# Moving GpSimd's copy of row numbers ahead of its write-backs in an attention edge stage

**Trace summary.** One profiled execution on the slowest core, in us unless ns is written; L12 is line 12 of the kernel. 1 busy time (PEld: TensorE's weight loads), 2 busy tenths in 40 slices (PEclk: granted clock), 3 DMA queues, 4 the chain that ended last, 5 costly groups with the idle time before them and its releaser, 6 DMA issues. The chain is left out here.

```text
span 25830.9 us, 415044 instructions
## 1 busy us (share of the span) xinstructions
PE 18580.6 (72%) x99738; PEld 14218.8 (55%) x99738; DVE 17464.0 (68%) x45106; ACT 10144.8 (39%) x31430; POOL 12427.8 (48%) x13048
## 2 busy tenths in 40 slices
PE   3555556666677788878877787836777897777799
PEld 2333322222466676667666676725555786555588
DVE  3555578888566676666666676785666787666688
ACT  1211134444255555555555565513333222333322
POOL 3555556566344455555544455516666103666400
PEclk8666678888788898888888898858888998888899
DMA  2444445555722233333322233341111101111200
GB/s 87 125 125 125 125 109 111 111 111 109 204 88 87 87 97 93 90 91 90 94 88 87 87 100 91 95 116 52 52 52 52 21 6 36 52 52 52 44 6 6
DMA packets 1798610, 2131.88 MB, mean 83 GB/s; under 512 B 621200, under 2 KB 1473328, under 8 KB 1797904
## 3 DMA queue, kind: packets, MB, share of 16 engines
q0 software_dynamic: 567456, 1314.26, 18.6%
q1 hardware_dynamic: 1231088, 816.86, 12.1%
HBM read 1518.49 MB, written 611.44 MB: 82 GB/s over the span
## 5 line engine op out<-in xcount | busy, mean ns | idle before, releaser
L1624 PE MATMUL e_sums<-e_feat,e_same 128*128 128x272 f32 x13824 | 3899.8, 449 | 1679.6 <-DVE e_feat L1680 1532.2
L1606 POOL DMA_INDIRECT e_rows<-x,e_take x3456 | 3494.1, 1011 | 2031.6 <-issue 1972.0
L1624 PEld LDWEIGHTS e_sums<-e_feat,e_same 128*128 128x128 f32 x13824 | 2982.8, 220 | 2596.3 <-issue 1769.3
L1073 POOL DMA_INDIRECT comb<-e_crow,e_at x1620 | 1673.3, 1033 | 3404.1 <-DVE e_crow L1362 2705.0
L629 PE MATMUL e_sums<-e_feat,e_same 128*128 128x480 f32 x3456 | 1950.5, 720 | 1324.1 <-DVE e_feat L697 1186.5
L1689 DVE TENSOR_TENSOR acc<-acc,e_sums 128x544 f32 x1728 | 1240.7, 718 | 2074.4 <-remote 962.4
L613 POOL DMA_INDIRECT e_rows<-table,e_take x1728 | 1928.3, 1116 | 1309.6 <-issue 1260.1
L1200 ACT ACTIVATE e_m<-e_th,e_yt 128x64 f32<-128x64 f32 x6480 | 2309.4, 432 | 0.0
L327 POOL DMA_INDIRECT pay_rows<-order_stage,order_put x1620 | 1570.0, 969 | 1277.6 <-DVE order_put L537 701.2
L629 PEld LDWEIGHTS e_sums<-e_feat,e_same 128*128 128x128 f32 x3456 | 796.7, 242 | 2478.1 <-issue 2385.9
L1642 ACT ACTIVATE e_feat<-e_rows 128x640 f32<-128x640 f32 x864 | 632.4, 732 | 3861.3 <-PE e_sums L1624 1716.0
(11 more groups left out here) (322 smaller groups left out, 46419.2 us busy)
## 6 DMA issues: line engine op xcount, KB each, us to landing
e_pay<-pay_rows SPq DMA_DIRECT2D x432, 470.0 KB
order_keys<-key_row SPq DMA_DIRECT2D x810, 128.0 KB
e_keys<-key_row SPq DMA_DIRECT2D x810, 128.0 KB
comb<-n_comb SPq DMA_DIRECT2D x600, 164.0 KB, 2.0
e_rows<-x,e_take POOLq DMA_INDIRECT x3456
order_feat<-in_attr_T SPq DMA_DIRECT2D x810, 64.0 KB
e_basis<-in_attr_T SPq DMA_DIRECT2D x1620, 32.0 KB
e_comps<-in_attr_T SPq DMA_DIRECT2D x1620, 32.0 KB
```

The costliest lines, as they stand in the source:

```text
L1073: pool.indirect_dma_start(out=combs[2 * w.j + q], out_offset=bass.IndirectOffsetOnAxis(ap=at[w.j][:, 4 + q:5 + q], axis=0), in_=crow[w.j][ ...
L1606: pool.indirect_dma_start(out=rows[t.j][:, q, :], out_offset=None, in_=x, in_offset=bass.IndirectOffsetOnAxis(ap=take[t.j][:, q:q + 1], ax ...
L1624: ins = pe.matmul(sums[b][q // G][:, 512 * h:512 * h + HALF], same[b][:, q, :], feat[b][:, q, h * HALF:(h + 1) * HALF], start=q % G == 0, ...
```

**Starting point.**

| what | before |
|---|---|
| median of 3 runs | 25,807.17 us (25,517.81 to 25,825.36) |
| the profiled execution, its time / its span | 25,832.49 / 25,830.9 us |
| mean granted TensorE clock of that execution | 0.837 of full speed |
| busy share of the span: TensorE, VectorE, ScalarE, GpSimd | 72%, 68%, 39%, 48% |
| TensorE, VectorE, GpSimd busy, 9,500 to 11,000 us (in the stage of the change) | 1,214.42, 1,027.32, 780.74 us of 1,500 |
| write-backs of the stage on GpSimd | 1,620, mean 1,033 ns, 3,404.1 us idle before them |

**Computes.**

```python
x = _layernorm(x + _L1_gnn_ref(x, edge_attr_16, edge_attr_4, ..., edge_index), axis=-1)
# in _L1_gnn_ref, per edge: rows of source and destination are added, scores per head,
# softmax over the edges of one destination, weighted sum of the messages per destination
```

**Change tried.** In GpSimd's step of the attention edge stage the copy of the next group's row numbers, with its waits, stands between the gathers and the write-backs. It stood behind the write-backs. Nothing else is changed.

```diff
                         for q in two:
                             pool.indirect_dma_start(out=crow[n.j][:, q, 0:COMB], ...)
+                    if s.exists():
+                        pool.wait_ge(wl, 16 * 9)
+                        if s.reuses(SLOTS):
+                            pool.wait_ge(srow_in[s.j], landed(s, 2, -1))
+                            pool.wait_ge(crow_in[s.j], landed(s, 2, -1))
+                            pool.wait_ge(written[s.j], landed(s, 2, -1))
+                        pool.tensor_copy(at[s.j][:, :].rearrange("p (k t) -> p k t", k=3),
+                                         g.lists[:, :].rearrange("p (k t) -> p k t", k=3)[:, :, bass.ds(s.t() * 2, 2)]).then_inc(at_set, 1)
                     w = s.back(5)
                     if w.exists():
                         pool.wait_ge(wl, 16 * 9)
...
                         for q in two:
                             pool.indirect_dma_start(out=combs[2 * w.j + q], ...)
-                    if s.exists():
-                        pool.wait_ge(wl, 16 * 9)
-                        if s.reuses(SLOTS):
-                            pool.wait_ge(srow_in[s.j], landed(s, 2, -1))
-                            pool.wait_ge(crow_in[s.j], landed(s, 2, -1))
-                            pool.wait_ge(written[s.j], landed(s, 2, -1))
-                        pool.tensor_copy(at[s.j][:, :].rearrange("p (k t) -> p k t", k=3),
-                                         g.lists[:, :].rearrange("p (k t) -> p k t", k=3)[:, :, bass.ds(s.t() * 2, 2)]).then_inc(at_set, 1)
```

**Estimate beforehand.** TensorE and VectorE were taken to bound the attention edge stage. Of VectorE's waits, worth at most 200 us, 34 us by DMA waits alone, it took 30 us as saved, giving 25,780 us, range 25,450 to 25,900.

**Effect.** Change in run time: +8.8%.

| | before | after |
|---|---|---|
| median | 25,717.68 us (10 runs) | 27,960.43 us (10 runs) |
| ratio, 95% interval | 1 | 1.0877 [1.0839, 1.0916] |
| profiled execution: time / span | the one shown above | 28,026.06 / 28,024.4 us |
| mean granted TensorE clock | 0.837 | 0.793 |

What follows compares the result with a forecast made beforehand.

Steps and rivals of the forecast that it cites:

- gathers start up to 1.0 us sooner: Attention edge stage, GpSimd: the copy runs while GpSimd would wait for the row; about 1.0 us a group, 818 us over 810 groups.
- VectorE does not wait for gathers: Attention edge stage: VectorE idled only 40.9 us in 2,000 before adding gathered rows, 6.9 us put down to a gather's DMA.
- The chain that sets the pace does not shorten: Attention edge stage: gathers already landed before VectorE wanted them, so earlier starts save little; 30 us taken, 200 us at most.
- GpSimd was the engine that waits: Attention edge stage: GpSimd idled 532.1 us in the 2,000 us read until VectorE had a row to write back.
- The strongest way to a slower kernel: GpSimd's copy delays write-backs until those of six groups ago land: 12.5 us a group against 12.1, 26,200 us; slower: chance 0.02.

**Why the prediction was wrong.**

It said 25,780 us, in effect no change; 27,960 us were measured, 8.8% slower.

- That the copy leaves the place between write-backs and gathers, and gathers start up to 1.0 us sooner: right. The pause went from 1.0 to 0.30 us, what stands between any two issues, and the first gather started 3.51 us after VectorE's row was ready instead of 4.32.
- That VectorE does not wait for gathers, so nothing is won by starting them sooner: right. The idle time before its addition was 40.9 us in 2,000 before and 29.8 after.
- "The chain that sets the pace does not shorten" was taken to mean that it stays as it was. This is the step that failed. It treated GpSimd's pause as idle time with no use, since GpSimd was the engine that waits, and put the effect of an unbroken run of DMA issues on TensorE at nothing without a reason. The pause had a use: TensorE's results come late (over 0.3 us behind the estimated end of the matmul's row) more often the further GpSimd is in a run of DMA issues without a break (99.8% or more of those due at the fifth or sixth issue in the changed kernel, none of those due while GpSimd had been idle for 2 us), and the pause let them out and started a new run. Without it, ScalarE got the scores 7.24 us after the first write-back instead of 4.88, and the group time was 14.94 us instead of 12.19.
- The strongest way to a slower kernel was named as the copy waiting for write-backs to land, some 400 us (its own 0.4 us a group makes some 320 us in 810 groups). The copy followed the last gather's issue at once: GpSimd idled 0.7 us in all before 132 of these copies. And with a spare copy between write-backs and gathers, the moved copy left where it is now, the kernel took 25,890 us, 1.0036 [0.9981, 1.0091] of before. The copy's new place was no part of the loss.

The main cause of the measured outcome is the lost pause of 1.0 us between GpSimd's write-backs and its gathers. It is shown by two runs and by the trace. The pause put back there with a copy that nobody reads gave 25,890 us; a pause of 1.8 us between them gave 25,408 us, faster than before. In the trace of the kernel before, 344 late results came out in the pause and 44 in the equally long issue behind it. Spare operations put ahead of the write-backs, which leave the six issues one run, gave 28,887 us; they moved the gathers by only 0.08 us, so why the kernel was slower still than the changed one is open. What it is in issuing a DMA that makes TensorE's results late is open too.

The trace of before had the sign of it. In its stretch of 8,000 to 10,000 us the rows of ScalarE and VectorE include these (columns as in the groups by line):

```profile
L1260 ACT ACTIVATE e_m2T<-e_ps_m 128x512 f32<-128x512 f32 x165 | 98.5, 597 | 517.1 <-remote 336.2 <-PE e_ps_m L1106 143.3 <-issue 37.6
L1309 DVE TENSOR_TENSOR e_lw<-e_ra,e_adot 128x136 f32<-128x136 f32 x166 | 50.0, 301 | 327.8 <-ACT e_ra L1216 306.3 <-issue 21.4
```

ScalarE waited 336.2 us for something that the profile doesn't name, ahead of a line that needs TensorE results alone. VectorE, which had been taken not to wait, waited 306.3 us for the scores that ScalarE reads from TensorE, ahead of the line behind its addition. Asking what ended these waits could have led to GpSimd's issues.

**What to carry to other kernels.**

When an instruction is moved out of a stream of DMA issues on GpSimd, look at what other engines finish in the gap that closes, not only at whether GpSimd had time to spare: here a pause of 1.0 us a group was worth 2,240 us. When a delay is put in to test an engine's slack, check in the trace that what follows starts later by it: here spare operations of 0.76 us behind GpSimd's wait moved the first write-back by 0.08 us, as they filled time that GpSimd spent idle before its first issue anyway. And where a consumer of TensorE starts long after the matmul's row has ended, and the wait has no name, believe the consumer, since that row's end is an estimate.

**What the runs showed of the hardware that was not expected.**

- TensorE's results came late by the place of GpSimd's indirect DMA in an unbroken run of them: 0.2% at the first issue, 37% at the second, 87% at the third, 100% at the sixth in the changed kernel, and much the same with fewer bytes.
- TensorE's results became visible up to several microseconds after the estimated end of their rows when GpSimd was issuing indirect DMAs, and three of them (L1124, L1188, L1100) could be seen within 0.12 us of each other at the end (semaphore updates at 9,025.06, 9,025.12 and 9,025.18 us). VectorE's and ScalarE's results kept their 0.01 us.
- It is mostly not the traffic: with rows of 128 bytes instead of 640 and 1,312 the kernel was still 1.0788 [1.0707, 1.0868] of before. The Trainium skill, "SBUF — State Buffer", section "SBUF: two separate sides", has engines and DMAs on separate ports that don't slow each other; by that rule fewer bytes would change nothing, and the run agrees in the main.
- Closing a gap in GpSimd's stream made the kernel slower, and filling a wider one with useless work made it faster: two spare additions and a copy between write-backs and gathers took the kernel to 0.9841 [0.9789, 0.9893] of before.
